# The scratch of q and k laid out by batch, and a stack loaded by three transfers in place of eight

## The diff under test

The scratch's dimensions go from (pair parity, side, half, batch, partition) to (pair parity, side, batch, half, partition), and the tile `qk` swaps half and batch in the same way, so that a batch's high and low rows lie one behind the other. A stack was loaded by eight transfers, each of 16 partitions x 8 KB. Now it is loaded by three: the high rows of q to partitions 0 to 31 and the low rows to 32 to 63, with a source that repeats its 16 rows twice, and k to all 64 partitions, with a source that repeats 32 rows twice. The repeat is the outermost dimension of the source, with a step of zero. The bytes that a stack takes stay the same, as do the stores.

```diff
--- before.py
+++ after.py
@@ -53,7 +53,7 @@
 HALF_SLOTS = SLOTS // 2
 LEAD = 24
 E_RING = 8
-STACK_DMAS = 8
+STACK_DMAS = 3
 ROW_K = 4 * DH + 1
 MAX_ROW = ROW_K
 COL_K = MAX_ROW + 2
@@ -335,7 +335,7 @@
                 for n in range(2 if p > 1 else 0):
                     k, turns = blocks(2 * (p - 2) + n)
                     sp.wait_ge(stacked[k], 16 * STACK_DMAS * turns)
-                sp.dma_start(dram["qk"][p % 2][side], qk[:, side].rearrange("p h b c t -> p h b (c t)")).then_inc(unstacked[p % 2], 16)
+                sp.dma_start(dram["qk"][p % 2][side], qk[:, side].rearrange("p b h c t -> p b h (c t)")).then_inc(unstacked[p % 2], 16)
 
             def restack(b):
                 p, n = divmod(b, 2)
@@ -345,10 +345,14 @@
                 if b >= RING:
                     sp.wait_ge(st_ready, (b - RING + 1) * HALF_SLOTS)
                 sp.wait_ge(unstacked[p % 2], 32 * (p // 2 + 1))
-                for u in range(4):
-                    for side, half in ((0, u // 2), (1, u % 2)):
-                        sp.dma_start(stack[k][DH * u:DH * u + DH, side].rearrange("p h t -> p (h t)"),
-                                     dram["qk_rows"][p % 2][side][half][n]).then_inc(stacked[k], 16)
+                to = stack[k][0:4 * DH].rearrange("p s h t -> p s (h t)")
+                halves = dram["qk_rows"][p % 2]
+                for half in range(2):
+                    sp.dma_start(to[2 * DH * half:2 * DH * half + 2 * DH, 0],
+                                 halves[0, n, half * DH:half * DH + DH].unsqueeze(0).to_broadcast(
+                                     [2, DH, HEADS * BT])).then_inc(stacked[k], 16)
+                sp.dma_start(to[:, 1], halves[1, n].unsqueeze(0).to_broadcast([2, 2 * DH, HEADS * BT]))\
+                    .then_inc(stacked[k], 16)
 
             def stack_max(b):
                 k, turns = blocks(b)
@@ -855,7 +859,7 @@
                     if p and side and n == 0:
 
                         act.wait_ge(unstacked[(p - 1) % 2], 32 * ((p - 1) // 2 + 1))
-                    act.activation(qk[:, side, 0, :, n, :], out[:].rearrange("p (b t) -> p b t", t=BT), ACT.Identity,
+                    act.activation(qk[:, side, :, 0, n, :], out[:].rearrange("p (b t) -> p b t", t=BT), ACT.Identity,
                                    bias=bias_qk[:, side, n:n + 1]).then_inc(half_ready, 1)
 
             def keep_values(fill):
@@ -1007,8 +1011,8 @@
                         .then_inc(done, 1)
                 else:
                     side = 1 if name == "keys" else 0
-                    dve.scalar_tensor_tensor(out=qk[:, side, 1, :, n, :], in0=out[:].rearrange("p (b t) -> p b t", t=BT),
-                                             scalar=bias_qk[:, side, n:n + 1], in1=qk[:, side, 0, :, n, :],
+                    dve.scalar_tensor_tensor(out=qk[:, side, :, 1, n, :], in0=out[:].rearrange("p (b t) -> p b t", t=BT),
+                                             scalar=bias_qk[:, side, n:n + 1], in1=qk[:, side, :, 0, n, :],
                                              op0=ALU.add, op1=ALU.subtract).then_inc(done, 1)
 
             def divide(fill):
@@ -1758,8 +1762,8 @@
     dram["rows"] = scratch("expert_rows", [EXPERTS * REGION + TOK, ROW], F32)
 
     qk = scratch("qk_scratch", [2, 2, 2, 2, P, KC * BT], BF16)
-    dram["qk"] = qk.rearrange("q s h b p x -> q s p h b x")
-    dram["qk_rows"] = qk.rearrange("q s h b (j g) x -> q s h b j (g x)", j=DH)
+    dram["qk"] = qk.rearrange("q s b h p x -> q s p b h x")
+    dram["qk_rows"] = qk.rearrange("q s b h (j g) x -> q s b (h j) (g x)", j=DH)
     lora = scratch("lora_scratch", [4, EXPERTS * RANK, LORA], BF16)
     dram["lora_stack"] = lora
     dram["lora_expert"] = lora.rearrange("g (e r) x -> g e r x", e=EXPERTS)
```

## The program it belongs to

```
def _L0_xattn_ref(q, k, v, wq, bq, wk, bk, wv, bv, wo, bo):
    qh, kh, vh = split_heads(q @ wq.T + bq), split_heads(k @ wk.T + bk), split_heads(v @ wv.T + bv)
    scores = jnp.einsum('bhsd,bhtd->bhst', qh, kh) / jnp.sqrt(D_K)
    attn = jax.nn.softmax(scores, axis=-1)
    ctx = jnp.einsum('bhst,bhtd->bhsd', attn, vh)
    return ctx.transpose(0, 2, 1, 3).reshape(B, S, D_MODEL) @ wo.T + bo

x = x + _L0_xattn_ref(_layernorm(x), ctx_1024, ctx_1024, ...)
x = x + _L0_ffn_ref(_layernorm(x), ...)
```

## The kernel as it stood

| | |
|---|---|
| time, median of 3 runs | 1376.85 us (1375.05 to 1377.23) |
| the profiled execution | 1372.68 us, span 1370.9 us |
| PE, VectorE, ScalarE, GpSimd busy over the span | 1263.6, 1057.9, 853.7, 497.9 us |
| transfers from the scratch into stacks | 256 of 128 KB, median 5.7 us from issue to landing |
| stores of q and k to the scratch | 32 of 512 KB, median 4.4 us |
| moved over the span | 157.11 MB, mean 115 GB/s |

### Its profile

How to read it: one execution, slowest core, us unless ns; L and a number is a source line. 1 busy time by engine, 2 the same in 40 slices (tenths; PEclk the granted TensorE clock), 3 DMA queues, 4 the chain that set the end, 5 groups by cost and what they waited for, 6 DMA issues and landing times.

```text
span 1370.9 us, 34939 instructions
## 1 busy us (share of the span) xinstructions
PE 1263.6 (92%) x11878; PEld 968.0 (71%) x11878; DVE 1057.9 (77%) x3029; ACT 853.7 (62%) x1780; POOL 497.9 (36%) x590
## 2 busy tenths in 40 slices
PE   3699999999999999999987788999999999999997
PEld 1356666666666666666555567888888888888886
DVE  3678879889899899998876756767776777777665
ACT  4277677777777777777665534555555555555554
POOL 4012323444224443234223443444444444444444
PEclk9699999999999999999999889999999999999999
DMA  5679655675665765755664244445544445434343
GB/s 179 119 183 192 126 127 123 152 156 130 139 122 148 164 133 133 147 124 119 110 190 130 55 109 86 95 63 102 95 92 89 91 73 100 81 60 64 61 67 54
DMA packets 109135, 157.11 MB, mean 115 GB/s; under 512 B 17017, under 2 KB 90793, under 8 KB 104873
## 3 DMA queue, kind: packets, MB, share of 16 engines
q1 hardware_dynamic: 82818, 119.81, 38.2%
q0 software_dynamic: 26160, 35.28, 16.4%
HBM read 87.36 MB, written 67.04 MB: 113 GB/s over the span
## 4 chain that ended last, share of the span: by engine, by line
PE 68%; POOL 12%; issue 7%; DVE 4%; DMA 4%; ACT 3%; SPq 2%; POOLq 0%; ACTq 0%; DVEq 0%
POOL expert_rows L559 7%; PE pv_bank L760 7%; PE bank L78 7%; PE bank L80 6%; PE bank L79 6%; PE s_bank L729 6%; PE st_bank L744 5%; PE s_bank L78 4%; PE s_bank L80 4%; PE s_bank L79 4%; PE pv_bank L78 2%; POOL ct_lo L528 2%; PE pv_bank L79 2%; PE pv_bank L80 2%; PE st_bank L1460 2%
## 5 line engine op out<-in xcount | busy, mean ns | idle before, releaser
L966 DVE TENSOR_REDUCE maxes<-s_bank 128x2 f32<-128x512 f32 x512 | 346.1, 684 | 73.6 <-PE s_bank L729 67.9
L827 ACT ACTIVATE expo<-st_bank 128x512 f32<-128x512 f32 x512 | 300.2, 597 | 61.5 <-PE st_bank L744 60.7
L1438 POOL DMA_INDIRECT out_y<-y_out,f_token x138 | 215.7, 1563 | 26.1 <-issue 13.2
L729 PE MATMUL s_bank<-stack 65*128 65x256 bf16 x1024 | 200.4, 278 | 12.3 <-DVE maxes L966 7.0
L744 PE MATMUL st_bank<-stack 67*128 67x256 bf16 x1024 | 197.9, 275 | 13.5 <-ACT expo L827 13.2
L1437 POOL TENSOR_TENSOR f_hold<-ones 128x1 f32<-128x1 f32 x138 | 66.3, 480 | 334.3 <-ACT y_out L1598 334.3
L78 PE MATMUL s_bank<-xt_hi,stack 128*128 128x256 bf16 x600 | 164.5, 274 | 15.5 <-DVE vals L1645 7.6
L1598 ACT ACTIVATE y_out<-y_sum,gate 128x256 f32<-128x256 f32 x138 | 62.7, 500 | 166.6 <-DVE y_sum L1709 156.0
L79 PE MATMUL s_bank<-xt_hi,stack 128*128 128x256 bf16 x600 | 164.3, 274 | 0.0
L80 PE MATMUL s_bank<-xt_lo,stack 128*128 128x256 bf16 x600 | 164.2, 274 | 0.0
L1645 DVE SCALAR_TENSOR_TENSOR vals<-s_bank,b,vals 128x256 f32<-128x256 f32 x150 | 72.4, 484 | 115.8 <-ACT vals L1563 115.4
(11 more groups left out here) (228 smaller groups left out, 3033.3 us busy)
## 6 DMA issues: line engine op xcount, KB each, us to landing
stack<-qk_scratch SPq DMA_DIRECT2D x256, 128.0 KB, 5.7
rows<-expert_rows SPq DMA_DIRECT2D x64, 260.0 KB, 2.8
qk_scratch<-qk SPq DMA_DIRECT2D x32, 512.0 KB, 4.4
x<-in_x SPq DMA_DIRECT2D x16, 512.0 KB, 8.2
ctx_in<-in_ctx SPq DMA_DIRECT2D x16, 512.0 KB, 9.3
out_y<-x SPq DMA_DIRECT2D x32, 256.0 KB, 7.3
expo<-in_w_units SPq DMA_DIRECT2D x18, 256.0 KB, 4.0
x<-in_w_units SPq DMA_DIRECT2D x18, 256.0 KB
```

The costliest lines, as they stand in the source:

```text
L729: ins = pe.matmul(s_bank[r % 2][:, n, :], stack[k][0:ROW_K, 0, h0 + n, a * P:(a + 1) * P], stack[k][0:ROW_K, 1, h0 + n, :], start=True, st ...
L827: act.activation(expo[:, s % E_RING], st_bank[s % 2][:], ACT.Exp, scale=SCALE).then_inc(exp_done, 1)
L966: dve.tensor_reduce(maxes[:, t, h0:h0 + 2], s_bank[r % 2][:], AX_X, ALU.max).then_inc(max_done, 1)
L1438: pool.indirect_dma_start(out=dram["y"], out_offset=bass.IndirectOffsetOnAxis(ap=token[:, a:a + 1], axis=0), in_=y_out[:, a, :], in_offset ...
```

## Timing with the edit

The kernel now needs 35.8% more time.

| | before | after |
|---|---|---|
| time, median of 10 runs each | 1375.95 us | 1869.29 us (1861.68 to 1877.56) |
| ratio to before | | 1.3582, interval 1.3547 to 1.3618 |
| span of the profiled execution | 1370.9 us | 1866.8 us |

The account below looks back on a forecast made before the run. Two DMA engines carrying each stack load were taken to bound the attention: +510 us over 15 steps and about 20 us at the first stack, summed as 1377 + 530, rounded down to 1890 us, range 1374 to 2300.

Parts of the forecast that it names:

- 1377 and 530: The prediction's sum for the whole kernel: 1377 us plus 530 us of added time, rounded down to 1890 us.
- Two engines carry a load: Attention's stack loads: divided along the source's outermost repeat of 2, two DMA engines carry 1 MB; chance 3 in 4.
- Fewer transfers save nothing in the steps, and 2 us at most at the start: Attention's stack loads: three issues for eight save some 2 us at the first stack, nothing in the steps behind it.
- 8 KB on one engine take between 0.34 and 1.1 us, with 0.5 in the middle, 33 us for a stack: Stack loads on two engines: 0.34 to 1.1 us per 8 KB, so 22 to 71 us a stack, middle 33.
- A step is two loads and 10 us of other transfers on the two engines, 76 us: Attention step: two loads plus some 10 us of other transfers on each engine, 76 us for 42; +510 over 15 steps.
- The first stack comes about 20 us late: Start of the attention: the first stack's load on two engines lands about 20 us later than before.
- The experts' stage stays: Experts' stage, behind the attention: its time was forecast as unchanged.

## Review

### Why the prediction was right, and which terms of its sum were not

The forecast was 1890 us, slower, and 1869.3 us were measured. (The terms of its sum, 1377 and 530, make 1907 and not 1890.) The direction and the mechanism were right; that the size came so near was in part luck, as the terms below show. The main cause is that a load whose source has an outermost dimension of 2 is carried by two of the 16 DMA engines. In the changed kernel the busy share of the 16 engines was 0.12 in the first load (34 to 40 us), at 52 GB/s, where it had been 1.00 at 116, and two packets were in flight in place of 16 or more. With the old layout, the old eight transfers and no repeat, only the 16 rows named as 2 groups of 8, the share was 0.13 and the kernel took 1735.6 us against 1375.6; named as 4 groups, 0.27 and 1384.8 us; and with the new layout and q's repeat kept but the 16 rows outermost (k without a repeat, in two transfers), 1.03 and 1368.4 us.

- **Two engines carry a load (given 3 chances in 4).** Right, as above. By the Trainium skill ("DMA: Bandwidth & Descriptors", section "Rules for kernel authors") a leading zero-stride broadcast of c copies confines a DMA to at most c engines; the trace agrees with 2 of 16. The real step of the two-group kernel acts in the same way, so it is the outermost size that counts and not the repeat.
- **Fewer transfers save nothing in the steps, and 2 us at most at the start.** Not isolated. TensorE was busy for 40.47 of every 42 us before and waited for no load after the first, so there was little to save; SyncE's issues for a stack fell from about 3.8 to 1.9 us. The kernel with four transfers over all 16 engines was 7 us faster than the one before, more than 2; its first load cost TensorE 1.2 us in place of 4.5, and where the rest comes from was not looked for.
- **8 KB on one engine take between 0.34 and 1.1 us, with 0.5 in the middle, 33 us for a stack.** The middle was too high. The rows of q moved at 51 GB/s over two engines, 0.31 us for 8 KB, below the lower bound; the rows of k, to 64 partitions, at 37 GB/s, up to 0.62 us. A stack of 1.05 MB alone so took about 24 us (10 and 14; an estimate from these two rates). The upper bound was read where 16 engines write to 16 partitions, and there the engine is not the limit: four engines already reach 110 GB/s into 16 partitions (27 each), 16 engines 116 (7 each), and 16 engines into 32 partitions 210. The Trainium skill ("SBUF — State Buffer", section "Door 1: The DMA port swizzle") measures 104 GB/s for partitions 0 to 15 and 189 for 0 to 31, since these reach 4 and 8 of SBUF's 16 ports. The 116 and 210 measured here lie 11 to 12% above them, which fits the partitions as the limit; but the transfers to 32 partitions here were also twice as large, and the two were not varied apart.
- **A step is two loads and 10 us of other transfers on the two engines, 76 us.** The size was near (73 us measured), but the way to it was not this. (The 10 us go by the lower price of 8 KB, the loads by the middle one.) The engines stand idle in between: a load takes 22 to 30 us from its last issue (27 on average), longer than its own 24 us since other transfers are moved with it, and then 8.4 to 10.9 us pass until the next one's last issue, since SyncE issues a load behind the store of the maxima, and those come from the row scores that wait for the load before. With the load issued ahead of that store the kernel took 1767.9 us, 101 less, in place of the unchanged time that full engines would give. A price per load that was too high and a loop that had been left out made up for one another.
- **The first stack comes about 20 us late.** Near: 18 us (row scores at 58.4 in place of 40.5 us). By the issue of the third stack 28.8 us were lost, and over the 14.5 steps behind it 452 us, for which the forecast had 510.
- **Only what exceeds the slack costs.** The prediction had no such term. From a stack's first issue to its first row scores mostly 13.2 to 15.5 us passed in the steps of the kernel before. Loads over four engines mostly fitted in (TensorE waited 20.7 us in all), those over two in the changed kernel, used 24 to 31 us after their first issue, did not (438.8 us).
- **The experts' stage stays.** Right: 675.9 and 676.4 us.

TensorE's granted clock in the attention fell from 0.97 to 0.77 of 2.4 GHz on average, as it stood idle for long stretches (0.50 from 771 to 782 us, in which it did nothing), and its busy time grew from 1263.6 to 1327.9 us. This is a consequence of the waits, but it has a price of its own: the attention is 495 us longer, and the waits for loads are 434 us of that (438.8 less the 4.5 of before). The rest, some 60 us, is as large as what TensorE's busy time grew by in this stage (634.6 to 699.1 us); that one is the other was not tried.

In the changed kernel a stack came every 36.5 us, in the kernel with eight transfers over two engines every 32.3 us. With eight transfers and both engines reading the same rows it stayed at 32.0, with three transfers of different rows at 36.0, so it goes with the three large transfers and not with the repeat. Within them it is the transfer of k to 64 partitions, at 37 GB/s where the others moved 51 to 54 over two engines. Open is what of it does that: its size, its 64 partitions, or the 32 partitions that lie between what the two engines write.

### What to carry to other kernels

Look at the outermost dimension of a transfer's source before merging transfers: a repeat of 2 put outermost here left 2 of 16 engines and cost 36%, while the same bytes with 16 rows outermost and the repeat moved inside (for k, given to two transfers) were even 0.7% faster than the eight small transfers. The sign in a profile is a DMA share that falls to about 2/16 while an engine waits for a load. A load costs only what exceeds the time from its issue to its use, here 13 to 15 us, so four engines cost 0.7% and two 26%. A busy share doesn't tell the rate of an engine: divide the bytes by it, for each transfer of its own.

### What the runs showed of the hardware

- A transfer of 16 rows of 8 KB named as 2 or 4 groups of rows used 2 or 4 DMA engines (share 0.13 and 0.27), at 27 to 28 GB/s each.
- Into 16 destination partitions, 4 engines moved 110 GB/s and 16 engines 116; into 32 partitions 16 engines moved 210. The share of busy engines reads 1.00 and 1.03 in the last two, so a full share doesn't say that the engines are what limits.
- Two engines, busy all the time, moved 51 to 54 GB/s in transfers to 16 and 32 partitions and 37 GB/s in one of 512 KB to 64 partitions (0.31 us and up to 0.62 us for a packet of 8 KB).
- A transfer of 8 KB issued behind a load on two engines took 24 us to land.
- Issues behind such loads took longer themselves: in the changed kernel one of 0.5 us took 6.3 us (at 34.6 us) and two of 1.5 us together took 14.1 (at 40.9 us), so the next load of x was issued at 55.0 us, before at 39.8.
